# Fewer filler products on TensorE ahead of an attention loop

## The edit

The block of 10 fillers between the two statistics products of the first layer is taken out, and the block before the first scores is cut from 40 to 22.

```diff
-        IDLE_FIRST = (12, 3, 24, 40, 8, 20, 4, 10)
+        IDLE_FIRST = (12, 3, 24, 22, 8, 20, 4)
...
                     pe.wait_ge(chan_total, 1)
                     pe.matmul(bank_stat[:, 0:1], mean, stat[:, QUADS:QUADS + 1], start=True, stop=True).then_inc(chan_mm, 1)
                     first_weights()
-                    idle_products(IDLE_BANKS[0], IDLE_FIRST[7])
                     pe.wait_ge(chan_squared, 1)
                     pe.matmul(bank_stat[:, 1:2], mean, stat[:, QUADS + 2:QUADS + 3],
                               start=True, stop=True).then_inc(chan_mm, 1)
```

## The program it belongs to

```python
xn = (x - mu) * rsqrt(var + 1e-05) * ln_gamma + ln_beta
tri_bias = einsum('bijc,hc->bhij', xn, w_bias)
q, k, v = ...                       # einsum('bijc,hdc->bijhd', xn, w)
scores = einsum('biqhd,bikhd->bihqk', q, k) + tri_bias[:, None] + mask_bias
a = softmax(scores, axis=-1)
o = einsum('bihqk,bikhd->biqhd', a, v)
g = sigmoid(einsum('bijc,hdc->bijhd', xn, wg) + bg)
x = x + einsum('bijk,ck->bijc', (o * g).reshape(...), wo) + bo
```

## Baseline

| | |
|---|---|
| time, median of 3 (lowest, highest) | 248.87 us (248.87, 249.2) |
| the profiled execution: time, span | 248.87 us, 247.1 us |
| TensorE busy | 217.6 us (88%) |
| ScalarE busy | 187.9 us (76%) |
| VectorE busy | 184.2 us (75%) |
| TensorE busy 60 to 100 us (in the loop) | 39.80 of 40 us |
| ScalarE busy 50 to 55 us | 5.00 of 5 us |
| all fillers (L1191) in the trace | 215 products |

### Its profile

One profiled execution on the slowest core, in us unless ns is written; L12 is line 12 of the kernel. 1 busy time (PEld: TensorE's weight loads), 2 busy tenths in 40 slices (PEclk: granted clock), 3 DMA queues, 4 the chain that ended last, 5 costly groups with the idle time before them and its releaser, 6 DMA issues. The chain is left out here.

```text
span 247.1 us, 6974 instructions
## 1 busy us (share of the span) xinstructions
PE 217.6 (88%) x2520; PEld 188.5 (76%) x2520; DVE 184.2 (75%) x356; ACT 187.9 (76%) x792; POOL 110.0 (45%) x110
## 2 busy tenths in 40 slices
PE   6999969789999999999999999999869866897930
PEld 6989629667988988888888988888759755796710
DVE  6757855457888788787879778777559959979890
ACT  0767873699988999899899989999756865576380
POOL 2100020257675585767576585744400338036271
PEclk9999997999999999999999999999999998897985
DMA  7600036655564554555564643420000000000048
GB/s 120 98 12 16 25 114 222 243 177 198 169 243 143 203 182 165 183 182 184 175 228 166 212 152 133 165 101 3 0 3 3 0 3 3 1 3 0 0 65 127
DMA packets 42992, 27.30 MB, mean 110 GB/s; under 512 B 24976, under 2 KB 42942, under 8 KB 42958
## 3 DMA queue, kind: packets, MB, share of 16 engines
q1 hardware_dynamic: 38614, 26.27, 33.2%
q10 hardware_dynamic: 4216, 0.51, 1.5%
q0 software_dynamic: 128, 0.08, 0.2%
HBM read 1.36 MB, written 1.18 MB: 10 GB/s over the span
## 5 line engine op out<-in xcount | busy, mean ns | idle before, releaser
L763 ACT ACTIVATE maps<-psum,neg_max 128x96 f32<-128x96 f32 x288 | 94.7, 359 | 10.6 <-PE psum L1419 6.9
L572 POOL TENSOR_TENSOR maps<-maps,rden 128x768 f32<-128x768 f32 x36 | 52.9, 1471 | 44.5 <-DVE rden L1119 44.5
L763 ACT ACTIVATION_READ_ACCUMULATOR maps<-psum,neg_max 128x1 f32 x288 | 64.9, 225 | 0.0
L1109 DVE TENSOR_REDUCE neg_max<-psum 128x8 f32<-128x768 f32 x36 | 34.4, 957 | 28.9 <-PE psum L1393 28.9
L1131 DVE COPY turned<-psum 96x1024 f32<-96x1024 f32 x36 | 43.6, 1212 | 4.7 <-PE psum L1419 3.2
L1419 PE MATMUL psum<-ident,maps 128*96 128x128 f32 x288 | 37.5, 273 | 0.8 <-DVE turned L1131 0.8
L1419 PEld LDWEIGHTS psum<-ident,maps 128*96 128x96 f32 x288 | 31.6, 126 | 2.1 <-DVE turned L1131 1.1
L1191 PE MATMUL psum<-tri_b,ones_r 128*96 128x192 f32 x215 | 27.1, 285 | 2.7 <-DVE ones_r L888 2.2
L1191 PEld LDWEIGHTS psum<-tri_b,ones_r 128*96 128x96 f32 x215 | 24.4, 190 | 3.5 <-DVE ones_r L888 2.2
L1386 PE MATMUL psum<-u_st,x_stack 128*128 128x384 f32 x72 | 25.4, 352 | 0.0
L1388 PE MATMUL psum<-u_st,x_stack 128*96 128x384 f32 x72 | 24.4, 340 | 0.0
(11 more groups left out here) (199 smaller groups left out, 420.5 us busy)
## 6 DMA issues: line engine op xcount, KB each, us to landing
u_st<-u_split SPq DMA_DIRECT2D x96, 192.0 KB
x_stack<-shared SPq DMA_DIRECT2D x40, 96.0 KB, 2.1
maps<-in_x SPq DMA_DIRECT2D x8, 144.0 KB, 3.6
out_y<-maps SPq DMA_DIRECT2D x8, 96.0 KB, 2.3
x_stack<-shared SPq DMA_DIRECT2D x4, 144.0 KB, 2.1
bias_lo<-gate_sb SPq DMA_DIRECT2D x24, 18.0 KB
out_y<-maps ACTq DMA_DIRECT2D x4, 96.0 KB, 3.7
x_stack<-shared SPq DMA_DIRECT2D x4, 48.0 KB, 1.9
```

What stands on the lines that cost most here:

```text
L572: pool.tensor_tensor(at, at, rden[:, rows, :].unsqueeze(3).to_broadcast([P, 2, H, N]), ALU.mult).then_inc(probs_ready, 1)
L763: e = act.activation(probs[:, t // 2 % SLOTS, t % 2, h], bank_s[t % 4][:, h * N:(h + 1) * N], ACT.Exp, bias=neg_max[:, t % BODY, h:h + 1], ...
L1109: dve.tensor_reduce(neg_max[:, rows_of(k), :], scores.rearrange("p r (h k) -> p r h k", h=H), AX.X, ALU.max, negate=True).then_inc(max_rea ...
```

## Timing with the edit

The edit cost 0.69% of the run time.

The changed kernel takes 250.66 us (median of 4, 250.49 to 250.81), the kernel before 248.96 us beside it (248.87 to 249.2). The ratio is 1.0069, with a 95% interval of 1.0047 to 1.0093: slower, by 1.70 us. The profiled execution of it took 250.1 us with a span of 248.3 us, so it is 1.2 us longer in the span than the one before (247.1). Three more executions on record took 250.0, 250.87 and 251.6 us.

A forecast was written before the change was run, and what follows sets the result against it. Before the attention loop, TensorE's useful products wait for other engines, and the 40 fillers end last before the first scores. Nothing for the ten and 0.7 us for the scores, off 248.87, gave 248.2 us, range 247.5 to 249.2.

The forecast's parts named there:

- Taking the ten out is worth nothing, as long as the clock stays at 2.4 GHz: Between the statistics products: removing 10 fillers leaves TensorE idle about 1 us, second product no earlier; worth nothing at 2.4 GHz.
- the strongest way to the other side: Idle time at 14.5 or 41.4 to 42.1 lowers the clock; about 249.9 us; chance of over 0.2% slower 0.17.
- The 40 fillers end last, by 0.7 to 0.9 us, so with 22 the scores come that much earlier: Before first scores: 40 fillers end at 43.17, after bias (42.00) and staged U (41.8 to 42.3).
- The 22 fillers end near 41.4, just as the clock rises, and the scores run at 2.4 GHz: Before first scores: fillers take about 0.16 us each at 1.2 GHz; scores begin near 42.1 to 42.3.
- ScalarE is saturated behind the first scores, so most of the lead lasts: After first scores: ScalarE saturated until 55, most of the 0.7 to 0.9 us lead lasts; 0.7 us in the sum.

## Looking back

### Why the prediction was wrong

The forecast was 248.2 us, in a range of 247.5 to 249.2: 248.87 less 0.7 us, gained because the first scores start earlier behind 22 fillers than behind 40, and nothing for the ten. The changed kernel took 250.66 us.

**The main cause.** Without the ten fillers between the two statistics products of the first layer, TensorE's clock fell from 2.4 to 1.2 GHz under the 48 centering products. These stand on the path: what follows in the front came as much later. They took 7.15 us instead of 5.48, and the changed kernel reached the statistics of the second layer 1.69 us late (186.59 against 184.90); its median is 1.70 us longer (250.66 against 248.96). With the ten out alone the kernel took 250.02 us against 248.85 (ratio 1.0072, 1.0029 to 1.0115; 1.0122 in an earlier measurement). With only the second block cut to 22 it took 248.73 us (ratio 0.9994, 0.9961 to 1.0027).

**Taking the ten out is worth nothing, as long as the clock stays at 2.4 GHz.** The first half was right: the second product waits for ScalarE's squares and started at 15.62 instead of 15.57. The condition failed, and this is the step that decided: the sum had nothing for it, and it cost 1.67 us. I had named a fall of the clock, after the idle time at 14.5 or that before the scores, as the strongest way to the other side, but priced it on 16 score products, at about 249.9 us. Of the 48 centering products, which are the first on the path behind the ten, the prediction said nothing; there the cost came. In all five traces with the ten out or only five of them kept (changed kernel twice, ten out alone twice, five kept) the clock fell between 15.6 and 17.9. In the two traces with the ten in place, and in the one with them moved behind the second product, it did not fall before 37. Each microsecond of centering at 1.2 GHz cost half a microsecond: 3.4 us at that level for the 1.67 us.

**The 40 fillers end last, by 0.7 to 0.9 us, so with 22 the scores come that much earlier.** The order of the waits was right. With the second block alone cut to 22 the scores waited for the transfers of U and began at 42.09 instead of 43.00; 0.12 us of this the execution was ahead before.

**The 22 fillers end near 41.4, just as the clock rises, and the scores run at 2.4 GHz.** This failed. I took the clock's course of one trace, down at 37.9 and up at 41.3, as a property of the kernel. With the 22 alone the stream is the same up to there and the clock did not fall at 37.9; the fillers took 2.14 us, TensorE idled 2.18 us, and the clock fell at 43.0 under the scores, which took 0.52 us each instead of 0.34. VectorE's first maximum of scores gained 0.33 us, the second lost 0.61 us.

**ScalarE is saturated behind the first scores, so most of the lead lasts.** This is the gain of 0.7 us in the sum. It did not show: in the trace nothing of it was left, and the timed ratio was 0.9994, though its interval (0.9961 to 1.0027) would still admit a gain of that size. With the 22 alone, neither the lead of the first maximum nor the loss of the second was left by the sixth maximum (59.86 us against 59.98, and this execution was 0.12 us ahead from the first statistics on). What evened them out was not tried.

**What stays open.** Whether the idle gap itself or the number of products around it matters: with the ten moved 1.7 us further on the clock held at the centering in the one trace taken, with 0.95 us of idle time ahead of it, and the time lay between (249.73 us, ratio 1.0037). With the ten out alone the median was 252.1 us the first time and 250.02 us the second. Of these 14 executions six are near 252 us, at a mean granted clock of 0.946 to 0.959, and eight at 249.2 to 250.4 us, at 0.958 to 0.970. The trace of a long one (252.83 us) has two low stretches of 6.8 us ahead of the loop, that of a short one (250.06 us) two of 3.4 us; what decides between them stays open. Both profiled executions of the changed kernel won back some 0.5 us late in the kernel, where the clock did not fall as it had before; whether its longer executions lack this was not seen.

The Trainium skill, on the page "TensorE: Matmul & The Clock Gate", section "Part 1: The HAM clock gate (the "warmup" mystery)", states that the window over which TensorE's activity is watched is free-running and is not reset when a kernel starts, and that the point of a transition varies from run to run for that reason. The traces agree that the point varies: with the ten out alone the clock fell at 16.1 in one execution and at 15.6 in another. That it stayed low for 3.4 us in the first and 6.8 us in the second is a difference of length besides.

### What to carry to other kernels

Fillers that end in a wait for another engine, as the ten did here, cost nothing, so taking them out gains nothing; judge them by what runs behind them on the path, here 5.48 us of centering that grew to 7.15, and once to 8.20. Where the path's next products follow within a few microseconds, price the loss of the clock first and the freed time last. And a clock course read from one trace is one draw: before a sum rests on it, look whether another execution of the same instructions shows it too.

### What the runs showed of the hardware

- The clock can fall well after an idle time. In the changed kernel TensorE idled from 14.67 to 15.62 and the clock fell at 17.9, when it had been at work again for over 2 us; the cost landed on products that had nothing to do with the gap. With the ten out alone it fell 0.2 us after TensorE resumed in one trace (15.40 and 15.6) and 0.9 us in the other (15.17 and 16.1).
- A low stretch ahead of the loop lasted 3.4 us in seven of the eight traces (17.9 to 21.3, 16.0 to 19.4, 16.1 to 19.5, 43.0 to 46.4), and 6.8 us twice in the eighth (15.6 to 22.5, 39.5 to 46.4); in the first of these two TensorE was busy from end to end.
- An idle time of 0.50 us was followed by a fall in one trace, one of 2.18 us was followed by 0.9 us at 2.4 GHz before the clock fell in another, and 0.95 us with ten more products behind it by none before 38.2.
- At 1.2 GHz 6 or 7 centering products touch a microsecond instead of 11 or 12, so a low stretch cost half of its own length wherever it covered them: 1.67 us for 3.4, and 2.72 us for 5.6.
